# Row sums by a transposing reduction and four products, biases summed by a transfer, and a changed last chain

**Profile.** One profiled execution on the slowest core, in us unless ns is written; L12 is line 12 of the kernel. 1 busy time (PEld: TensorE's weight loads), 2 busy tenths in 40 slices (PEclk: granted clock), 3 DMA queues, 4 the chain that ended last, 5 costly groups with the idle time before them and its releaser, 6 DMA issues.

```text
span 784.9 us, 11212 instructions
## 1 busy us (share of the span) xinstructions
PE 776.4 (99%) x3736; PEld 647.9 (83%) x3736; DVE 597.1 (76%) x919; ACT 397.0 (51%) x550; POOL 0.4 (0%) x7
## 2 busy tenths in 40 slices
PE   9999999999999999999999999999999999999996
PEld 6878888888888888888888888888888888888886
DVE  6999999989899898998967565564656556564554
ACT  5655645646456464454654545455444545545452
POOL 0000000000000000000000000000000000000000
PEclk9999999999999999999999999999999999999999
DMA  8966665745647556465575656657574665757551
GB/s 304 354 216 207 198 243 163 256 167 193 239 146 241 174 197 235 156 241 187 178 243 182 196 207 209 219 189 241 167 252 146 214 212 192 238 181 243 162 170 45
DMA packets 54059, 160.93 MB, mean 205 GB/s; under 512 B 5008, under 2 KB 17936, under 8 KB 54032
## 3 DMA queue, kind: packets, MB, share of 16 engines
q1 hardware_dynamic: 45680, 151.54, 57.1%
q10 hardware_dynamic: 8352, 9.05, 3.4%
HBM read 152.17 MB, written 8.39 MB: 205 GB/s over the span
## 4 chain that ended last, share of the span: by engine, by line
PE 92%; DVE 5%; DMA 2%; ACT 1%; issue 0%; SPq 0%; DVEq 0%
PE ps_main L807 82%; PE ps_epi L730 5%; DMA raw<-adj_t 2%; PE ps_epi L718 2%; DVE lo L454 2%; DVE acc L639 2%; PE ps_main L829 1%; PE ps_epi L721 1%; DVE xs L454 1%; PE ps_epi L752 0%; PE ps_epi L839 0%; ACT hi L288 0%; DVE st_lo L454 0%; ACT st_hi L288 0%; DVE tt L488 0%
## 5 line engine op out<-in xcount | busy, mean ns | idle before, releaser
L288 ACT ACTIVATE hi<-raw 128x1024 fp32r<-128x1024 f32 x254 | 268.9, 1059 | 253.4 <-PE ps_main L807 232.7
L454 DVE TENSOR_TENSOR lo<-raw,hi 128x1024 fp32r<-128x1024 f32 x254 | 309.9, 1220 | 99.6 <-ACT hi L288 99.0
L807 PE MATMUL ps_main<-hi,xs 128*128 128x512 f32 x1120 | 354.6, 391 | 0.4 <-DVE lo L454 0.4
L807 PE MATMUL ps_main<-hi,zs 128*128 128x512 f32 x880 | 275.1, 389 | 0.0
L807 PEld LDWEIGHTS ps_main<-hi,xs 128*128 128x128 f32 x1120 | 210.3, 188 | 44.8 <-issue 1.3
L807 PE MATMUL ps_main<-lo,xs 128*128 128x512 f32 x560 | 218.3, 390 | 0.0
L807 PEld LDWEIGHTS ps_main<-hi,zs 128*128 128x128 f32 x880 | 165.2, 188 | 33.9
L807 PE MATMUL ps_main<-lo,zs 128*128 128x512 f32 x440 | 171.2, 389 | 0.0
L639 DVE TENSOR_TENSOR acc<-acc,raw 128x1024 f32<-128x1024 f32 x112 | 136.1, 1215 | 0.0
L807 PEld LDWEIGHTS ps_main<-lo,xs 128*128 128x128 f32 x560 | 105.3, 188 | 20.7 <-issue 0.2
L807 PEld LDWEIGHTS ps_main<-lo,zs 128*128 128x128 f32 x440 | 82.6, 188 | 16.5
(11 more groups left out here) (102 smaller groups left out, 384.5 us busy)
## 6 DMA issues: line engine op xcount, KB each, us to landing
raw<-adj_t SPq DMA_DIRECT2D x256, 512.0 KB, 3.4
res<-x_nat SPq DMA_DIRECT2D x11, 512.0 KB, 5.8
xt_sb<-xt SPq DMA_DIRECT2D x8, 512.0 KB, 5.6
x_scratch<-tt ACTq DMA_DIRECT2D x8, 512.0 KB, 4.2
res<-x_scratch SPq DMA_DIRECT2D x8, 512.0 KB, 6.3
out<-tt ACTq DMA_DIRECT2D x7, 512.0 KB, 6.9
tt<-x_nat SPq DMA_DIRECT2D x3, 512.0 KB, 5.1
acc<-x_nat ACTq DMA_DIRECT2D x1, 512.0 KB, 4.7
```

The source lines that it names most:

```text
L288: return act.activation(dst, src, ACT.Copy)
L454: return dve.tensor_tensor(dst, src, hi_part.bitcast(f32), ALU.subtract)
L807: last = pe.matmul(ps[:, f, :], stationary(layer, part, jt, f), mov[:, slot(u), cols], start=(jt == 0 and i == 0), stop=(jt == JT - 1 and ...
```

**Old kernel.**

| what | value |
| --- | --- |
| median of three runs | 788.57 us (788.52 to 789.35) |
| profiled execution, its own time | 786.71 us |
| its span in the profile | 784.9 us |
| granted TensorE clock | 0.999 of full speed |
| TensorE busy | 776.4 us (99%) |
| VectorE busy | 597.1 us (76%) |
| ScalarE busy | 397.0 us (51%) |
| chain of waits that ended last | TensorE 92%, VectorE 5%, transfers 2%, ScalarE 1% |
| VectorE's idle time before it scales the product in the first layer (line 488, 32 instructions) | 9.7 us, most of it (9.3) waiting for TensorE |
| issue of the three bias loads | 31.8, 32.3 and 32.7 us, each lands 4.4 to 4.8 us later |
| all 64 + 32 products of the row sums (line 752), duration of one | 163 ns at the median |

**Reference program.**

```python
# x: 4096 x 256, adj: 4096 x 4096, weights 256 x 256, all f32
deg = adj.sum(axis=1, keepdims=True) + 1e-5
x = layernorm(x + relu((adj / deg) @ x @ W_neigh.T + b_neigh + x @ W_self.T + b_self))
rowsum = adj.sum(axis=1)
d = where(rowsum > 0, rowsum ** -0.5, 0.0)
x = layernorm(x + relu((d[:, None] * adj * d[None, :]) @ x @ W + b))
# layernorm: (x - mean) / sqrt(var + 1e-5) over the 256 columns
```

**Change tried.** The row sums take another way. Before, VectorE folds `acc` from 1024 to 512 columns, then three parts of 128x512 are made in turn by ScalarE and VectorE, and TensorE does twelve products with one column of ones. Now VectorE transposes `acc` in 32x32 squares and adds within them (one `tensor_reduce` with `apply_transpose`, 128x1024 to 128x32), folds that to 128x16 and splits it into three bf16 parts alone; TensorE does four products of 12 columns with slices of a constant matrix, which GpSimd builds at the start; VectorE adds the three parts. The two first-layer biases are added by an accumulating transfer on GpSimd's queue and not by VectorE. In the last epilogue the second half is reordered: ScalarE squares the deviations of one tile while VectorE takes the statistics of the other, the roots are taken with the epsilon as ScalarE's bias, and the last scale and shift are formed side by side.

```diff
+QP = 32
+QS = IB // QP
...
-        bias_s = sb("bias_s", [P, F])
+        unit_mat = sb("unit_mat", [P, P + 3 * QP], bf16)
+        block_sums = sb("block_sums", [P, 2 * QS])
+        sum_parts = sb("sum_parts", [P, 3, QS], bf16)
+        row_sums = sb("row_sums", [P, TB])
...
-                for dst, src in ((bias0, bn_in), (bias_s, bs_in), (bias1, b1_in)):
+                for dst, src in ((bias0, bn_in), (bias1, b1_in)):
...
+            pool.memset(unit_mat[:, :], 0.0).then_inc(unit_set, 1)
+            pool.wait_ge(unit_set, 1)
+            pool.memset(unit_mat[:, P - QP:P], 1.0).then_inc(unit_set, 1)
+            pool.wait_ge(unit_set, 2)
+            for g in range(P // QP):
+                diagonal = unit_mat[g * QP:(g + 1) * QP, P - QP:P]
+                pool.affine_select(diagonal, diagonal, [[-1, QP]], ALU.is_equal, 0.0, base=0, channel_multiplier=1)\
+                    .then_inc(unit_set, 1)
+
+            pool.wait_ge(bias_full, 32)
+            pool.dma_start(bias0[:, :], bs_in.rearrange("(a n) -> a n", a=1).to_broadcast([P, F]), accum_op=ALU.add)\
+                .then_inc(bias_summed, 16)
...
-                if layer == 0 and v == 0:
-                    act.wait_ge(acc_folded, e + 1)
-                    act.activation(sum_part(0, parity), acc[:, parity, 0:IB], ACT.Copy).then_inc(part1_ready, 1)
-                if layer == 0 and v == 1:
-                    act.wait_ge(rest_ready, e + 1)
-                    act.activation(sum_part(1, parity), acc[:, parity, 0:IB], ACT.Copy).then_inc(part2_ready, 1)
...
+                def square_root():
+                    act.wait_ge(root_ready, 2 * NB)
+                    act.activation(root[:, 0:HT], root_in[:, 0:HT], ACT.Sqrt).then_inc(root_taken, 1)
+
+                def square_deviations():
+                    act.wait_ge(mean_ready, 2 * (2 * NB - 1) + 1)
+                    act.activation(ps_epi[:, HT, 0:F], tt[:, HT, :], ACT.Square, bias=nmean[:, HT:HT + 1],
+                                   accum_out=squares[:, HT:HT + 1]).then_inc(squares_ready, 1)
+
+                def deviations():
+                    act.wait_ge(squares_ready, (2 * NB - 1) * TB + 1)
+                    act.activation(root[:, HT:HT + 1], squares[:, HT:HT + 1], ACT.Sqrt, bias=eps[:, :], scale=1.0 / F)\
+                       .then_inc(root_taken, 1)
+                    act.wait_ge(spread_ready, 1)
+                    act.activation(root[:, TB - 1:TB], mv[:, TB - 1, 1:2], ACT.Sqrt, bias=eps[:, :]).then_inc(root_taken, 1)
 
                 def normalise(h, t):
                     act.wait_ge(norm_ready, 2 * NB + h)
+                    if h == 1:
+                        act.wait_ge(last_rstd, 1)
...
-                square_root(1)
+                square_deviations()
+                deviations()
...
+            def sums_to_parts(e, parity, step):
+
+                sums = block_sums[:, 0:QS]
+                if step == 0:
+                    dve.wait_ge(acc_done, e * NU + NU)
+                    link(dve.tensor_reduce(block_sums[:, :], acc[:, parity, :].rearrange("p (c j) -> p c j", j=QP),
+                                           AX.X, ALU.add, apply_transpose=True))
+                if step == 1:
+                    linked()
+                    link(dve.tensor_tensor(sums, sums, block_sums[:, QS:2 * QS], ALU.add))
+                if step == 2:
+                    linked()
+                    link(dve.tensor_copy(sum_parts[:, 0, :], sums))
+                    linked()
+                    link(dve.tensor_tensor(sums, sums, sum_parts[:, 0, :], ALU.subtract))
+                if step == 3:
+                    linked()
+                    link(dve.tensor_copy(sum_parts[:, 1, :], sums))
+                    linked()
+                    dve.tensor_tensor(sum_parts[:, 2, :], sums, sum_parts[:, 1, :], ALU.subtract)\
+                       .then_inc(parts_ready, 1)
+
             def degrees(e, p):
 
-                sums_of_rows = ps_epi[:, TB - 1, 0:TB]
                 if p == 0:
                     dve.wait_ge(rs_summed, e + 1)
-                    link(dve.tensor_scalar(rdeg[:, :], sums_of_rows, EPS_DEG, None, ALU.add))
+                    dve.tensor_reduce(row_sums[:, :], ps_epi[:, TB - 1, 0:3 * TB].rearrange("p (i t) -> p t i", i=3),
+                                      AX.X, ALU.add).then_inc(rs_copied, 1)
                 if p == 1:
-                    dve.tensor_scalar(pos[:, :], sums_of_rows, 0.0, None, ALU.is_gt)
+                    dve.wait_ge(rs_copied, e + 1)
+                    link(dve.tensor_scalar(rdeg[:, :], row_sums[:, :], EPS_DEG, None, ALU.add))
+                    dve.tensor_scalar(pos[:, :], row_sums[:, :], 0.0, None, ALU.is_gt)
+                if p == 2:
                     linked()
                     link(dve.reciprocal(rdeg[:, :], rdeg[:, :]))
-                if p == 2:
-                    dve.tensor_scalar(root_in[:, TB:2 * TB], sums_of_rows, TINY, None, ALU.max)\
-                       .then_inc(rs_copied, 1)
+                    dve.tensor_scalar(root_in[:, TB:2 * TB], row_sums[:, :], TINY, None, ALU.max)
...
-                rest = acc[:, parity, 0:IB]
-                if (v, p) == (0, 1) and layer == 0:
-                    dve.wait_ge(part1_ready, e + 1)
-                    dve.tensor_tensor(rest, rest, sum_part(0, parity), ALU.subtract).then_inc(rest_ready, 1)
-                if (v, p) == (1, 1) and layer == 0:
-                    dve.wait_ge(part2_ready, e + 1)
-                    dve.tensor_tensor(sum_part(2, parity), rest, sum_part(1, parity), ALU.subtract)\
-                       .then_inc(part3_ready, 1)
+                if (v, p) in ((0, 1), (0, 2), (1, 0), (1, 1)) and layer == 0:
+                    sums_to_parts(e, parity, ((0, 1), (0, 2), (1, 0), (1, 1)).index((v, p)))
...
-                            dve.wait_ge(bias_full, 48)
-                            dve.tensor_tensor(bias0[:, :], bias0[:, :], bias_s[:, :], ALU.add)
+                            dve.wait_ge(bias_summed, 16)
+                            dve.wait_ge(bias_full, 32)
...
-                    if layer == 0 and u == NU - 1:
-                        dve.wait_ge(acc_done, g0 + NU)
-                        dve.tensor_tensor(a[:, 0:IB], a[:, 0:IB], a[:, IB:UW], ALU.add).then_inc(acc_folded, 1)
...
+                def last_spreads():
+                    linked(but=1)
+                    dve.tensor_scalar(nmean[:, HT:HT + 1], sums[:, HT:HT + 1], -1.0 / F, None, ALU.mult)\
+                       .then_inc(mean_ready, 1)
+                    statistics(TB - 1)
+                    linked()
+                    dve.bn_aggr(mv[:, TB - 1, :], stats[:, TB - 1, :]).then_inc(spread_ready, 1)
+                    dve.wait_ge(squares_ready, n * TB + 1)
+                    link(dve.tensor_scalar(root_in[:, HT:HT + 1], squares[:, HT:HT + 1], 1.0 / F, EPS_NORM,
+                                           ALU.mult, ALU.add))
+                    dve.wait_ge(spread_ready, 1)
+                    link(dve.tensor_scalar(root_in[:, TB - 1:TB], mv[:, TB - 1, 1:2], EPS_NORM, None, ALU.add))
+
+                def last_scales():
+                    r, q, a = inv_root[:, HT:TB], newton[:, HT:TB], root_in[:, HT:TB]
+                    shift, last_q = nmr[:, TB - 1:TB], newton[:, TB - 1:TB]
+                    dve.wait_ge(root_taken, 2 * NB + HT)
+                    link(dve.reciprocal(r, root[:, HT:TB]))
+                    linked()
+                    link(dve.scalar_tensor_tensor(out=q, in0=a, scalar=-0.5, in1=r, op0=ALU.mult, op1=ALU.mult))
+                    link(dve.scalar_tensor_tensor(out=shift, in0=mv[:, TB - 1, 0:1], scalar=-1.0,
+                                                  in1=inv_root[:, TB - 1:TB], op0=ALU.mult, op1=ALU.mult))
+                    linked()
+                    link(dve.tensor_tensor(q, q, r, ALU.mult))
+                    linked()
+                    dve.scalar_tensor_tensor(out=r, in0=q, scalar=1.5, in1=r, op0=ALU.add, op1=ALU.mult)\
+                       .then_inc(last_rstd, 1)
+                    dve.scalar_tensor_tensor(out=shift, in0=last_q, scalar=1.5, in1=shift, op0=ALU.add, op1=ALU.mult)\
+                       .then_inc(norm_ready, 1)
 
                 stationary_lo(0)
                 stationary_lo(1)
-                rows(0)
+                scaled_rows(0)
+                spreads()
                 stationary_lo_late(0)
-                scales(0)
-                rows(1)
-                scales(1)
-                dve.wait_ge(norm_ready, 2 * NB + 1)
-                dve.tensor_scalar(tt[:, HT, :], tt[:, HT, :], rstd[:, HT:HT + 1], nmr[:, HT:HT + 1],
-                                  ALU.mult, ALU.add).then_inc(y_ready, 1)
+                scales()
+                scaled_rows(HT)
+                last_spreads()
+                last_scales()
+                dve.wait_ge(last_rstd, 1)
+                dve.tensor_scalar(tt[:, HT, :], tt[:, HT, :], nmean[:, HT:HT + 1], rstd[:, HT:HT + 1],
```

(54 more changed lines are left out.)

**Predicted.** TensorE was taken to set the time, busy for 776.4 of 784.9 us. Gains of 1.65 (row sums), 0.4 (end of first block) and 0.6 us (end) sum to 2.65, giving 785.9 us, range 784.8 to 788.1.

**Effect.** Change in run time: -0.39%.

| what | before | after |
| --- | --- | --- |
| median of six executions each | 788.77 us (787.66 to 789.35, and one of 2789.86) | 785.01 us (784.41 to 786.01) |
| ratio | | 0.9961, interval 0.9951 to 0.9971, that is 3.1 us less |
| profiled execution, its own time | 786.71 us | 785.47 us |
| its span | 784.9 us | 783.7 us |

The two profiles differ by 1.2 us only. The one of before is of a quick execution, 2.1 us under the median; that of after is 0.5 over its own. The size of the gain therefore has to be read from the times, and only its places from the traces.

A forecast was written before the change was run, and what follows sets the result against it.

The forecast's parts named there:

- Row sums: TensorE, each first-layer block: four 12-column products take about 0.10 us, not 0.31; 1.65 us less over eight blocks.
- End of the first block: TensorE's wait before the product at 54.70 us goes, as bias addition and fold leave VectorE's path; 0.4 us less.
- Last chain: Kernel end, statistics to normalising, 2.6 us in series: one set of statistics moves to ScalarE; about 0.6 us less.
- VectorE's added work: First layer, per block: about 0.4 us more on VectorE, fitting into its 1.2 us of idle waiting for TensorE.
- the forecast's slow case: Transposing reduction takes 2.4 us, TensorE waits some 0.6 us in each of eight blocks, near 790.7 us; slower: chance 0.09.
- The bias transfer: Summed bias, wanted at about 48 us, has its first load issued at 31.8, which leaves time.

**Why the prediction was right, and where a term was mis-sized.**

The kernel became 3.1 us faster (ratio 0.9961, 0.9951 to 0.9971; by the medians 3.6 to 3.8) where 2.65 was forecast, and 2.4 us in a second set of runs (0.9969). The main cause, good for 1.65 us, is TensorE's own time: the row sums of a block cost four short products and no longer twelve. TensorE is busy 99% of the span, and in the first layer it sets the pace from the third block on, so what leaves its order leaves the time. The distance between blocks fell from 49.79 to 49.59 us, 0.2 in each of eight blocks. With twelve products put back and all else kept as changed, the kernel took 786.92 us, 0.21% or 1.65 us more than the changed kernel beside it (1.46 by the medians); its blocks lay 49.83 us apart, so this run costs some 0.3 us more in all than the old form, with 49.79, would.

- Row sums, forecast 1.65 us at 0.026 us per short product: right. The traces show 0.11 to 0.12 us per block for four where twelve took 0.31. A product of twelve columns starts 0.025 us behind the one before it, as one of one column does. The Trainium skill, in "TensorE: Matmul & The Clock Gate", section "Back-to-back issue gap", has a floor of about 25 ns between products of up to 64 columns. The traces agree: 25 ns with 1, 4 and 12 columns, behind a first step of 37 to 40.
- End of the first block, where TensorE waits for VectorE's split of the first unit, forecast 0.4 us: the mechanism was right. This wait, 0.35 and 0.36 us with about 0.1 of slow restart in both profiles of before, is in none of the four profiles that keep VectorE free there. With a pass over the bias and the reduction put ahead of that split it is 0.87 us, and the kernel 0.7 us slower by the medians, with intervals that overlap. That run loads VectorE with 1.7 us there where before had 1.1, so it shows the place and that the wait is VectorE's, and is no measure of the bias or the fold alone. That the kernel as a whole gains these 0.45 us the traces do not show (see below).
- Last chain, statistics of two tiles shared by VectorE and ScalarE, forecast 0.6 us: the mis-sized term. It gave about 0.4 us from the last products to the end. From the first scaling to the start of the last normalising, the chain is 3.77 us where it was 4.14: 0.48 gained behind the start of the statistics, 0.11 lost ahead of it. The roots became two of 0.28 to 0.29 us (one of 0.20 before), the second starts 0.20 behind the first, and the mean that was added stands ahead of the statistics. With the old chain alone put back the time rose by 0.2 us, within its uncertainty; the traces carry this one.
- VectorE's added work, forecast 0.4 us per block and held to be hidden: about 0.2 us per block (the reduction's 1.24, five operations and a small sum of 0.17 to 0.18 each, against three passes of 0.68), and hidden from the third block on, where the period fell by no less than the eight products. The reduction took 1.24 us, as a plain pass of its size does (1.22), and not the 2.4 of the forecast's slow case. The Trainium skill, in "Vector Engine (DVE) Microarchitecture Reference", section "The reshape front-end and per-opcode configuration", says that the transposing is pipelined at one element per cycle and lane; the trace agrees in so far as the transposing pass took 1.24 us and the plain one 1.22.
- The bias transfer was early enough: issued at 37.6 us, landed 5.5 us later, wanted at 49.0.

What was not foreseen is that the waits of the first 90 us wander. TensorE waited at 48.1 us (0.31 us) and 85.9 (0.44 us) in one profile of the changed kernel and at 35.6 (1.07 us), 41 and 48.8 in another. In the traces this cancels the gain of the first block: the row sums of the second block begin at 110.77 and 110.85 us in the changed kernel, and at 110.09 and 110.72 before, though one wait is gone and one period is shorter by 0.2. A small part is that TensorE's first product starts at 1.54 us in the changed kernel and at 1.46 before.

Open: the three places that the traces show come to 2.5 us (1.65, 0.45 and 0.42) without what is lost elsewhere in the first 110 us, and the three changes put back one at a time cost 1.5, 0.7 and 0.2 us by their medians, which is 2.4; only the first of these is clear of the noise. The first comparison measured 3.1. Both profiles of before are of executions under its median, by 2.1 and 0.6 us, so what its usual execution loses beyond them stands in no trace. Waits at 30 to 42 us were in four of five profiles of the changed kernel and its variants and in neither of before; whether the change brings them was not settled.

**What to carry to other kernels.**

Where TensorE sets the pace and its products have few columns (1 to 12 here), count the products and not their columns: small sums are cheapest as few short products, and VectorE can shrink the data first with one transposing reduction at the price of a plain pass. Look for the waits where another engine is late, here one place at the end of the first block, and move that engine's small work behind the split that TensorE waits for; then look whether the wait turns up elsewhere, as it did here at the start. Compare times for the size of a gain below half a per cent, and traces for its place: two single profiles were 1.2 us apart where the times said 3.1.

**What the runs showed of the hardware.**

Short bf16 products with 128x128 weights of their own start 25 ns apart, with 1, 4 or 12 columns alike; the second of a group starts 37 to 40 ns behind the first. Twelve take 0.31 us to the next large product and four 0.11. The first large f32 product behind such a group takes about 0.09 us more until the next one (0.31 to 0.33 against 0.23), whether there were four or twelve. VectorE's reduction with transposing in 32x32 squares took 1238 ns for 128x1024 f32, a plain addition of that size 1217. An accumulating transfer of 128 KB from GpSimd's queue occupied GpSimd for 1.01 us and landed 4.7 to 6.0 us after its issue in the five profiles that have it, 5.5 in the first; there the plain one of the same size on SyncE's queue took 4.0.
